# A vision tower with a state-space layer and routed experts: a bias turn, dt's bias, conv taps, square sums and an output projection put in another order

## The chip, the cores and the metric

The kernel runs on one core of one Trainium2 chip. The metric is the device time of one execution in microseconds. Three runs of the kernel before took 129.21 to 129.43 us; their median is 129.32 us.

## The reference

Eight images of 64 patches give 512 tokens. The reference has three parts:

- tokens: five shifted copies of the image are cut into patches, normalised over their features with gamma and beta, and projected to 192 features, plus a bias;
- a state-space layer with a residual: `h = h + attn(layernorm(h))`. Its input projection gives z (384 columns), xBC (512 columns) and dt (6 columns); xBC goes through a causal convolution of four taps and a silu; `dt = softplus(dt + dt_bias)`; the scan over each image gives y; y is gated with silu(z), divided by the root of its mean square and projected back to 192;
- a feed-forward layer with a residual: a router picks one of nine experts for each token; expert 0 runs on all tokens, and the picked one on its own tokens.

What the change touches, cut from the reference:

```python
dt = jax.nn.softplus(zxbcdt[..., D_INNER + CONV_DIM:] + dt_bias)
...
y = y * jax.nn.silu(z)
y = y * jax.lax.rsqrt(jnp.mean(y * y, axis=-1, keepdims=True) + 1e-05) * norm_w
return y @ W_out.T
```

## The kernel before

All the data of the layers stays on the chip. The 512 tokens are four tiles of 128, two tiles to a half. Every engine has its own program, written out by hand in the order of its work, and semaphores tie them together; nothing is reordered by a planner, so an instruction that waits holds up everything behind it on its engine.

**First stretch: from the token projection to the conv.** TensorE projects the tokens of the second half (`project`, L1146, and the sums of squared pixels, `quad`, L1097). Behind that its program reads (L1222 to L1255): `turn(0, ...)` transposes the normalised tokens u of tiles 0 and 1 (L1196); `token_squares(1)` sums the second half's squares (L1137); the expert biases b1 are transposed into bank 0 (L1228); then come four projections of xBC for half 0 (`project_xbc`, L1209), one of z (`project_z`, L1217), the turn of tiles 2 and 3, another z, the projection of dt for all four tiles (L1243), `project_xbc(0, 1)`, the transposition of dt (L1249), and the rest of half 1. Each transposition of u is copied from PSUM to uT by ScalarE (`keep_turned`, L583, two instructions), and the projections of that half wait for both copies (`uT_ready`).

dt has six columns, so its projection works in 32-column tiles of TensorE, one for each tile of tokens, which run beside each other:

```python
for k in range(2):
    for i in range(TILES):
        last = mm(ps[i * QW:(i + 1) * QW, 4, 0:P], win[:, k, DI:DI + QW], uT[0:DH, k, i * P:(i + 1) * P], ...
```

ScalarE's program in this stretch: copy b1 (L603), `last_tap` of three chunks of half 0 (L610), the uT copies of half 1, the copy of dt (L633), `last_tap(0, 1)`, the softplus in three steps (Abs L636, Exp L637, Ln L638 with a table load), then `last_tap` of the other three chunks, and the silus (L620 to L627).

VectorE's program: mean and variance of tiles 2 and 3 (L775 to L785), `centred`, `scaled`, the moments, `conv(0, 0)` (three taps, L833), the normalisation of tiles 2 and 3 (L751), `conv(1, 0)`, `conv(2, 0)`, the addition of dt's bias (L847), `conv(0, 1)`, dt and adt (L851, L853), and the last three chunks' taps. POOL computes the inverse roots (`inverse_root`, L451).

**Second stretch: behind the scan.** TensorE ends the scan (`ssd`, L1291), then does `y_sums(0)` (L1300), output projections 0 and 1 (L1307), `y_sums(1)`, output projections 2 and 3, and the turn of the second norm (L1196). VectorE: `gate(0)` (L886), `add_squares(0)` (L893), `gated_variance(0)` (L902), `gate(1)`, `mixed(0)` (L920), `add_squares(1)`, `mixed(1)`, the moments. ScalarE squares the gated y of each half (`square_gated`, L659). POOL takes the root of each variance.

**The end.** POOL gathers rows and base rows for the eight expert slots (`gather`, L496; `gather_base`, L504) and scatters the results (L511). Behind the scatters it loads how many spare slots are in use (L531), branches on it, and waits for the last scatters to land (L540).

Of the kernel before, what the change touches and what calls it, by code (L numbers as in the profile page):

```python
# [19 lines left out]
P = 128  # L20
# [70 lines left out]
def vit_tower(nc, xT_d, wtok_d, const_d, vec_d, win_d, wout_d, ws_d, b2_d, w1a_d, w1b_d, w2_d, rows_d, base_d, out_d):  # L91
    ctx = ExitStack()
    with ctx:
        def sb(name, shape, dt=FP32):
            return ctx.enter_context(nc.sbuf_tensor(name, shape, dt))

        def sem(name):
            return ctx.enter_context(nc.semaphore(name))
# [72 lines left out]
        dtx = sb("dtx", [P, TILES, NH])  # L171
# [105 lines left out]
        dt_biased = sem("dt_biased")  # L277
# [155 lines left out]
        def _(pool):  # L433
# [87 lines left out]
            for j in range(4):  # L521
                gather_base(j)
            pool.wait_ge(out_stored, 16)
# [6 lines left out]
            pool.wait_ge(overflow_known, 1)  # L530
            spare = pool.value_load(who_i[0:1, OVER:OVER + 1], min_val=0, max_val=OVER)  # L531
# [11 lines left out]
        def _(act):  # L543
            done = [0]

            def link(ins):
                done[0] += 1
                ins.then_inc(act_done, 1)
                act.wait_ge(act_done, done[0])
# [52 lines left out]
            act.wait_ge(b1_turned, 1)  # L602
            act.activation(b1[:], ps[:, 0, 0:NE * FC].rearrange("p (f e) -> p e f", e=NE), ACT.Copy).then_inc(b1_ready, 1)  # L603
# [29 lines left out]
            act.activation(part[:, 0:P], ps[:, 4, 0:P], ACT.Copy).then_inc(dt_copied, 1)  # L633
            last_tap(0, 1)
            act.wait_ge(dt_biased, 1)
            link(act.activation(dta[:], dtx[:], ACT.Abs))  # L636
# [24 lines left out]
            square_gated(0)  # L661
            square_gated(1)
# [56 lines left out]
        def _(dve):  # L719
            done = [0]  # L720

            def link(ins):
                done[0] += 1
                ins.then_inc(dve_done, 1)
                dve.wait_ge(dve_done, done[0])
# [86 lines left out]
            normalise((0, 1), 2, u_ready)  # L812
            token_mean(1)
# [10 lines left out]
            def conv(n, half):  # L824

                c = (n + 3) % NC4
                cols = HALF[half] if n < NC4 - 1 else slice(0, TOKENS)
                dve.wait_ge(last_tap_ready, half * (NC4 - 1) + n + 1)
                for k in range(1, TAPS):
                    w = vec[:, V_CW + c * TAPS + TAPS - 1 - k:V_CW + c * TAPS + TAPS - k]  # L830
                    a3 = acc[:, c, cols].rearrange("p (b l) -> p b l", l=SEQ)[:, :, k:]
                    p3 = ps[:, c, cols].rearrange("p (b l) -> p b l", l=SEQ)[:, :, 0:SEQ - k]
                    ins = dve.scalar_tensor_tensor(a3, p3, w, a3, ALU.mult, ALU.add)  # L833
                    if k < TAPS - 1:
                        link(ins)
                    else:
                        ins.then_inc(conv_ready, 1)

            conv(0, 0)
            normalise((2, 3), 4, u_ready)  # L840
            conv(1, 0)
            conv(2, 0)

            dve.wait_ge(dt_turned, 1)
            dtb = vec[:, V_DTB:V_DTB + NH].unsqueeze(1).to_broadcast([P, TILES, NH])
            dt_rows = ps[:, 4, P:2 * P].rearrange("p (t n) -> p t n", n=QW)[:, :, 0:NH]
            dve.tensor_tensor(dtx[:], dt_rows, dtb, ALU.add).then_inc(dt_biased, 1)  # L847
# [3 lines left out]
            link(dve.scalar_tensor_tensor(dt[:], dtx[:], 0.0, dta[:], ALU.max, ALU.add))  # L851
# [76 lines left out]
            add_squares(0)  # L928
            gated_variance(0)
            gate(1)  # L930
            dve.wait_ge(rstd_ready, 5)
            mixed(0)
            add_squares(1)
# [157 lines left out]
        def _(pe):  # L1091
# [120 lines left out]

            def project_z(c, half):

                cols = HALF[half]
                for k in range(2):
                    last = mm(ps[:, ZB[c], cols], win[:, k, c * P:(c + 1) * P], uT[0:DH, k, cols],  # L1217
                              start=(k == 0), stop=(k == 1))
                if half:
                    last.then_inc(z_ready, 1)  # L1220

            pe.wait_ge(consts_loaded, 16)  # L1222
            turn(0, u_ready, ln1_parts, LN1[0], u_turned)
            pe.wait_ge(csc_ready, 1)
            token_squares(1)
            pe.wait_ge(b1_loaded, 16)
            for f in range(FC):
                last = pe.transpose(ps[:, 0, f * NE:(f + 1) * NE], b1r[:, f * P:(f + 1) * P], ident[0:NE, 0:NE])  # L1228
            last.then_inc(b1_turned, 1)
            pe.wait_ge(win_loaded, 16)  # L1230
            pe.wait_ge(uT_ready[0], 2)
            project_xbc(0, 0)
            pe.wait_ge(b1_ready, 1)
            for n in range(1, NC4):
                project_xbc(n, 0)
            pe.wait_ge(h_ready, TILES)
            project_z(0, 0)
# [3 lines left out]
            for k in range(2):  # L1241
                for i in range(TILES):
                    last = mm(ps[i * QW:(i + 1) * QW, 4, 0:P], win[:, k, DI:DI + QW],  # L1243
                              uT[0:DH, k, i * P:(i + 1) * P], start=(k == 0), stop=(k == 1),
                              skip_group_check=True, tile_position=(0, i * QW))
            last.then_inc(dt_projected, 1)
# [72 lines left out]
            pe.wait_ge(dt_biased, 1)  # L1319
# [17 lines left out]
            ssd(3)  # L1337
            pe.wait_ge(wout_scaled, DC)
            y_sums(0)
            out_projection(0)  # L1340
            out_projection(1)
            y_sums(1)
            out_projection(2)
# [233 lines left out]
```

## Time and profile before

| what | value |
|---|---|
| median of three runs | 129.32 us (129.21 to 129.43) |
| the profiled execution | 129.64 us |
| its span, from the first to the last instruction | 127.7 us |
| mean granted TensorE clock over the span | 0.988 of full speed |
| TensorE busy | 115.5 us (90%) |
| VectorE, ScalarE, POOL busy | 65.9, 51.3, 39.8 us |

Names in the profile: PE is TensorE, PEld its weight load, DVE VectorE, ACT ScalarE, POOL GpSimd, SP SyncE; a "q" behind a name is the engine's queue. L1209 is line 1209 of the kernel. A timeline row gives the start, the time from the first start to the last end of a merged group, the line, the operation, out<-in with shapes, and how many; in brackets the idle time before it and what ended that. One fp32 matmul is two MATMUL instructions. In the chain that ended last each step is followed back to what released it. Only the clock of PE is granted in levels: 1.00 is 2.4 GHz.

### The profile page before, as it was taken

Reading aid. Unit: us, or ns where it says so; the run is one execution under the profiler, and the core shown is the slowest. Engines: PE = TensorE matmul, PEld = TensorE weight load, DVE = VectorE, ACT = ScalarE, POOL = GpSimd, SP = SyncE. Lnnn points to the kernel's source line nnn. Section 1 sums busy time; section 2 is a strip of 40 time slices with the busy share of each in tenths; the row PEclk is TensorE's granted clock in tenths of the full one; section 3 lists DMA queues with packets and bytes.
Section 4 is the critical chain, followed back from the end, with each engine's and each line's share of the span. In section 5 each row is a group of like instructions: output and inputs, shape, how many; then the busy total and the mean of one; then the engine's idle time right before and its main releaser. Section 6 shows DMA issues by size and latency. Waiting matters only on the chain.

```text
span 127.7 us, 2477 instructions
## 1 busy us (share of the span) xinstructions
PE 115.5 (90%) x902; PEld 93.0 (73%) x902; DVE 65.9 (52%) x225; ACT 51.3 (40%) x134; POOL 39.8 (31%) x66
## 2 busy tenths in 40 slices
PE   5966899999999979988898999999999999999930
PEld 2324455977878856877686558999999999999930
DVE  1199991541997894779651867548133023211130
ACT  4144433632435999533103583004613531551300
POOL 7200000220295540002420007872566552333150
PEclk9999999999999999999999999999999999999995
DMA  3999999999999999994004001497552311200010
GB/s 38 362 404 394 350 332 290 264 314 303 322 311 317 306 294 287 297 298 153 0 0 128 0 0 29 114 85 137 152 88 44 64 23 31 46 8 0 4 36 18
DMA packets 13287, 21.23 MB, mean 166 GB/s; under 512 B 1752, under 2 KB 9290, under 8 KB 13274
## 3 DMA queue, kind: packets, MB, share of 16 engines
q1 hardware_dynamic: 11978, 18.95, 48.7%
q0 software_dynamic: 1152, 1.93, 9.2%
q10 hardware_dynamic: 144, 0.17, 1.2%
q8 instruction: 8, 0.13, 0.4%
q14 instruction: 5, 0.04, 0.1%
HBM read 19.51 MB, written 1.97 MB: 168 GB/s over the span
## 4 chain that ended last, share of the span: by engine, by line
PE 67%; DVE 15%; ACT 6%; DMA 5%; issue 2%; POOL 1%; SPq 1%; POOLq 0%
PE ps L1408 13%; PE ps L1395 8%; PE ps L1146 7%; PE ps L1378 6%; PE ps L1399 5%; DVE arena L763 5%; DMA arena<-wtok_dram 5%; PE ps L1359 5%; PE ps L1097 4%; DVE arena L833 4%; PE ps L1209 4%; PE ps L1367 2%; PE ps L1307 2%; PE ps L1196 2%; PE ps L1354 1%
## 5 line engine op out<-in xcount | busy, mean ns | idle before, releaser
L696 ACT ACTIVATE arena<-ps,b 128x128 f32<-128x128 f32 x48 | 13.2, 375 | 28.0 <-PE ps L1399 28.0
L451 POOL TENSOR_TENSOR rstd<-var,minus_half 128x2 f32<-128x2 f32 x8 | 5.5, 697 | 45.5 <-DVE var L785 24.3
L1408 PE MATMUL ps<-w,arena 128*128 128x192 f32 x96 | 17.0, 328 | 0.0
L1066 DVE SCALAR_TENSOR_TENSOR arena<-ps,arena 128x192 f32<-128x192 f32 x8 | 3.3, 418 | 25.3 <-PE ps L1408 21.0
L1408 PEld LDWEIGHTS ps<-w,arena 128*128 128x128 f32 x96 | 15.4, 190 | 0.2
L1146 PE MATMUL ps<-arena 128*128 128x193 f32 (+1 forms) x64 | 13.1, 342 | 2.6 <-DVE arena L763 2.6
L1146 PEld LDWEIGHTS ps<-arena 128*128 128x128 f32 (+1 forms) x64 | 10.2, 189 | 6.5 <-DVE arena L763 4.9
L763 DVE SCALAR_TENSOR_TENSOR arena<-arena,vec 128x192 f32<-128x192 f32 (+1 forms) x31 | 12.5, 418 | 1.6 <-ACT arena L564 0.7
L511 POOL DMA_INDIRECT out<-arena,tok_w x8 | 8.0, 1005 | 15.9 <-DVE arena L1066 14.3
L1395 PE MATMUL ps<-xr,w1a 128*128 128x128 f32 x96 | 12.0, 275 | 0.0
L496 POOL DMA_INDIRECT arena<-expert_rows,tok_u x8 | 7.9, 982 | 13.2 <-DVE tok_u L993 11.1
L1395 PEld LDWEIGHTS ps<-xr,w1a 128*128 128x128 f32 x96 | 11.7, 192 | 0.0
L833 DVE SCALAR_TENSOR_TENSOR arena<-ps,vec,arena 128x252 f32<-128x252 f32 (+5 forms) x21 | 10.5, 510 | 0.9 <-ACT arena L610 0.3
L504 POOL DMA_INDIRECT arena<-token_base,tok_u x8 | 7.7, 959 | 5.5 <-DMA token_base<-h 3.4
L1378 PE MATMUL ps<-w,arena 128*128 128x192 f32 x48 | 8.4, 328 | 0.0
L1378 PEld LDWEIGHTS ps<-w,arena 128*128 128x128 f32 x48 | 7.7, 190 | 0.2 <-issue 0.2
L1209 PE MATMUL ps<-uT,win 96*128 96x256 f32 x32 | 7.5, 385 | 0.0
L1399 PE MATMUL ps<-xr,w1b 64*128 64x128 f32 x96 | 7.5, 289 | 0.0
L564 ACT ACTIVATE arena<-arena,vec 128x192 f32<-128x192 f32 (+1 forms) x8 | 3.7, 457 | 9.3 <-DMA arena<-wtok_dram 9.3
L1097 PE MATMUL ps<-arena,vec 128*32 128x256 f32 (+4 forms) x80 | 7.2, 410 | 0.0
L1359 PE MATMUL ps<-uT,w1a 128*128 128x256 f32 x24 | 6.2, 393 | 0.6 <-DVE uT L926 0.6
L1399 PEld LDWEIGHTS ps<-xr,w1b 64*128 64x128 f32 x96 | 6.0, 187 | 1.0
(182 smaller groups left out, 182.4 us busy)
## 6 DMA issues: line engine op xcount, KB each, us to landing
w<-w_dram SPq DMA_DIRECT2D x9, 576.0 KB, 12.6
w1a<-w1a_dram SPq DMA_DIRECT2D x9, 384.0 KB, 11.0
arena<-wtok_dram SPq DMA_DIRECT2D x7, 480.0 KB, 7.3
w1b<-w1b_dram SPq DMA_DIRECT2D x18, 96.0 KB, 11.2
arena<-xT_dram SPq DMA_DIRECT2D x6, 256.0 KB, 8.6
win<-win_dram SPq DMA_DIRECT2D x1, 676.5 KB, 12.0
token_base<-h SPq DMA_DIRECT2D x4, 96.5 KB, 3.5
expert_rows<-u SPq DMA_DIRECT2D x1, 384.0 KB, 2.6
```

The lines of the kernel that those rows point to most:

```text
L511: pool.indirect_dma_start(out_d, bass.IndirectOffsetOnAxis(ap=tok_w[:, j:j + 1], axis=0), y_s[:, j % 4], None, bounds_check=TOKENS - 1, oo ...
L696: last = act.activation(hT[:, j % 2, f * P:(f + 1) * P], ps[:, l1_bank(j, f), l1_cols(f)], ACT.Gelu, bias=bias[:, f:f + 1])
L763: ins = dve.scalar_tensor_tensor(wc[0:n, t, 0:D], wtok[0:n, t, s], g, wc[0:n, t, 0:D], ALU.mult, ALU.add)
L833: ins = dve.scalar_tensor_tensor(a3, p3, w, a3, ALU.mult, ALU.add)
L1097: return mm(ps[q * QW:q * QW + rows, bank, cols], lhs, rhs, start=(n < QUADS), stop=(n >= total - QUADS), skip_group_check=True, tile_posi ...
L1146: last = mm(ps[:, TB[i], 0:D + 1], xT[0:n, t, i * P:(i + 1) * P], wc[0:n, t], start=(t == 0), stop=(t == KT - 1), skip_group_check=True)
L1209: last = mm(ps[:, c, cols], win[:, k, XC0 + c * P:XC0 + (c + 1) * P], uT[0:DH, k, cols], start=(k == 0), stop=(k == 1))
L1359: mm(ps[:, UB[f], HALF[half]], w1a[:, 0, f * P:(f + 1) * P], uT[:, 0, HALF[half]], start=(half == 0), stop=False, skip_group_check=True)
L1378: last = mm(ps[:, DB[i % 2], 0:D], hT0[:, f, i * P:(i + 1) * P], w2[:, 0, f], start=(f == 0), stop=(f == FC - 1))
L1395: mm(ps[:, l1_bank(j, f), l1_cols(f)], w1a[:, e, f * P:(f + 1) * P], xr[:, j % 2, 0], start=(f < 2), stop=False, skip_group_check=True)
L1399: last = mm(ps[:, l1_bank(j, f), l1_cols(f)], w1b[r, e, f // 2], xr[r, j % 2, 1], start=False, stop=True, skip_group_check=True, tile_posi ...
L1408: last = mm(ps[:, 4 + j % 2, 0:D], hT[:, j % 2, f * P:(f + 1) * P], w2[:, expert(j), f], start=(f == 0), stop=(f == FC - 1))
```

## The change

- TensorE does `token_squares(1)` ahead of `turn(0)`. The transposition of b1 moves from there to behind `ssd(3)`, into bank 3, and its copy on ScalarE to behind `square_gated(0)`; the waits move with it, and the first projection waits for the square rows' copy, which reads bank 0.
- dt's projection is cut in two: `project_dt(0)` for tiles 0 and 1 stands behind the four projections of half 0, `project_dt(1)` where all of it stood.
- dt's bias is added by ScalarE's copy of the turned dt rows, from a column that VectorE makes in two small instructions behind the normalisation of tiles 0 and 1. The addition on VectorE is gone; Abs and dt read PSUM.
- VectorE does the first tap of `conv(0, 0)`, then the normalisation of tiles 2 and 3, then the other two taps.
- Behind the scan TensorE does `out_projection(0)` ahead of `y_sums(0)`; VectorE does `gate(1)` ahead of `gated_variance(0)`, and `add_squares(1)` ahead of `mixed(0)`.
- POOL loads the number of spare slots ahead of its scatters.

```diff
...
         table_out = sb("table_out", [P, 1])
-        dtx = sb("dtx", [P, TILES, NH])
+        dtb_pick = sb("dtb_pick", [P, TILES, NH])
+        dtb_col = sb("dtb_col", [P, 1])
         dta = sb("dta", [P, TILES, NH])
...
         zs_ready = sem("zs_ready")
-        dt_biased = sem("dt_biased")
+        dtb_ready = sem("dtb_ready")
         softplus_ready = sem("softplus_ready")
...
                 gather_base(j)
+            pool.wait_ge(overflow_known, 1)
+            spare = pool.value_load(who_i[0:1, OVER:OVER + 1], min_val=0, max_val=OVER)
             pool.wait_ge(out_stored, 16)
...
             pool.wait_ge(spare_targets_ready, 1)
-            pool.wait_ge(overflow_known, 1)
-            spare = pool.value_load(who_i[0:1, OVER:OVER + 1], min_val=0, max_val=OVER)
             for o in range(OVER):
...
             keep_turned(0)
-            act.wait_ge(b1_turned, 1)
-            act.activation(b1[:], ps[:, 0, 0:NE * FC].rearrange("p (f e) -> p e f", e=NE), ACT.Copy).then_inc(b1_ready, 1)
...
             act.wait_ge(dt_projected, 1)
-            act.activation(part[:, 0:P], ps[:, 4, 0:P], ACT.Copy).then_inc(dt_copied, 1)
+            act.wait_ge(dtb_ready, 1)
+            act.activation(part[:, 0:P], ps[:, 4, 0:P], ACT.Identity, bias=dtb_col[:]).then_inc(dt_copied, 1)
             last_tap(0, 1)
-            act.wait_ge(dt_biased, 1)
-            link(act.activation(dta[:], dtx[:], ACT.Abs))
+            act.wait_ge(dt_turned, 1)
+            dt_rows = ps[:, 4, P:2 * P].rearrange("p (t n) -> p t n", n=QW)[:, :, 0:NH]
+            link(act.activation(dta[:], dt_rows, ACT.Abs))
             link(act.activation(dta[:], dta[:], ACT.Exp, scale=-1.0))
...
             square_gated(0)
+            act.wait_ge(b1_turned, 1)
+            act.activation(b1[:], ps[:, 3, 0:NE * FC].rearrange("p (f e) -> p e f", e=NE), ACT.Copy).then_inc(b1_ready, 1)
             square_gated(1)
...
             normalise((0, 1), 2, u_ready)
+            dve.wait_ge(consts_loaded, 16)
+            own = ident.rearrange("p (t n) -> p t n", n=QW)[:, :, 0:NH]
+            dtb = vec[:, V_DTB:V_DTB + NH].unsqueeze(1).to_broadcast([P, TILES, NH])
+            link(dve.tensor_tensor(dtb_pick[:], own, dtb, ALU.mult))
+            dve.tensor_reduce(dtb_col[:], dtb_pick[:], AX.XY, ALU.add).then_inc(dtb_ready, 1)
             token_mean(1)
...
-            def conv(n, half):
+            def conv(n, half, taps=range(1, TAPS)):
...
                 dve.wait_ge(last_tap_ready, half * (NC4 - 1) + n + 1)
-                for k in range(1, TAPS):
+                for k in taps:
                     w = vec[:, V_CW + c * TAPS + TAPS - 1 - k:V_CW + c * TAPS + TAPS - k]
...
-            conv(0, 0)
+            conv(0, 0, (1,))
             normalise((2, 3), 4, u_ready)
+            conv(0, 0, (2, 3))
             conv(1, 0)
...
-            dve.wait_ge(dt_turned, 1)
-            dtb = vec[:, V_DTB:V_DTB + NH].unsqueeze(1).to_broadcast([P, TILES, NH])
-            dt_rows = ps[:, 4, P:2 * P].rearrange("p (t n) -> p t n", n=QW)[:, :, 0:NH]
-            dve.tensor_tensor(dtx[:], dt_rows, dtb, ALU.add).then_inc(dt_biased, 1)
             conv(0, 1)
...
             dve.wait_ge(a_ready, 1)
-            link(dve.scalar_tensor_tensor(dt[:], dtx[:], 0.0, dta[:], ALU.max, ALU.add))
+            dt_rows = ps[:, 4, P:2 * P].rearrange("p (t n) -> p t n", n=QW)[:, :, 0:NH]
+            link(dve.scalar_tensor_tensor(dt[:], dt_rows, 0.0, dta[:], ALU.max, ALU.add))
             eab = ea[:].unsqueeze(1).to_broadcast([P, TILES, NH])
...
             add_squares(0)
+            gate(1)
             gated_variance(0)
-            gate(1)
+            add_squares(1)
             dve.wait_ge(rstd_ready, 5)
             mixed(0)
-            add_squares(1)
             mixed(1)
...
+            def project_dt(half):
+
+                for k in range(2):
+                    for i in (2 * half, 2 * half + 1):
+                        last = mm(ps[i * QW:(i + 1) * QW, 4, 0:P], win[:, k, DI:DI + QW],
+                                  uT[0:DH, k, i * P:(i + 1) * P], start=(k == 0), stop=(k == 1),
+                                  skip_group_check=True, tile_position=(0, i * QW))
+                return last
+
             def project_z(c, half):
...
             pe.wait_ge(consts_loaded, 16)
-            turn(0, u_ready, ln1_parts, LN1[0], u_turned)
             pe.wait_ge(csc_ready, 1)
             token_squares(1)
-            pe.wait_ge(b1_loaded, 16)
-            for f in range(FC):
-                last = pe.transpose(ps[:, 0, f * NE:(f + 1) * NE], b1r[:, f * P:(f + 1) * P], ident[0:NE, 0:NE])
-            last.then_inc(b1_turned, 1)
+            turn(0, u_ready, ln1_parts, LN1[0], u_turned)
             pe.wait_ge(win_loaded, 16)
             pe.wait_ge(uT_ready[0], 2)
-            project_xbc(0, 0)
-            pe.wait_ge(b1_ready, 1)
-            for n in range(1, NC4):
+            pe.wait_ge(square_rows_copied, 2)
+            for n in range(NC4):
                 project_xbc(n, 0)
             pe.wait_ge(h_ready, TILES)
+            project_dt(0)
             project_z(0, 0)
...
             pe.wait_ge(uT_ready[1], 2)
-            for k in range(2):
-                for i in range(TILES):
-                    last = mm(ps[i * QW:(i + 1) * QW, 4, 0:P], win[:, k, DI:DI + QW],
-                              uT[0:DH, k, i * P:(i + 1) * P], start=(k == 0), stop=(k == 1),
-                              skip_group_check=True, tile_position=(0, i * QW))
-            last.then_inc(dt_projected, 1)
+            project_dt(1).then_inc(dt_projected, 1)
             project_xbc(0, 1)
...
             pe.wait_ge(conv_ready, NC4 + 1)
-            pe.wait_ge(dt_biased, 1)
+            pe.wait_ge(adt_ready, 1)
             segments(0)
...
             ssd(3)
+            pe.wait_ge(b1_loaded, 16)
+            for f in range(FC):
+                last = pe.transpose(ps[:, 3, f * NE:(f + 1) * NE], b1r[:, f * P:(f + 1) * P], ident[0:NE, 0:NE])
+            last.then_inc(b1_turned, 1)
             pe.wait_ge(wout_scaled, DC)
+            out_projection(0)
             y_sums(0)
-            out_projection(0)
             out_projection(1)
             y_sums(1)
+            pe.wait_ge(b1_ready, 1)
             out_projection(2)
...
```

## Rows read from the trace of the kernel before

**Rows 1.** The page's chain that ended last: shares of the span by engine.

```profile
PE 67%; DVE 15%; ACT 6%; DMA 5%; issue 2%; POOL 1%; SPq 1%; POOLq 0%
```

**Rows 2.** The chain in order of time, 31 to 41 us: start us, us, what.

```profile
31.49 0.34 PE ps L1137 x4
31.83 0.47 PE ps L1228 x6
...
32.32 3.69 PE ps L1209 x16
...
38.22 0.57 PE ps L1243 x16
38.79 1.08 PE ps L1209 x4
...
39.89 0.56 ACT arena L610
40.46 0.12 ACT dta L636
```

**Rows 3.** Table by stretches: PE, PEld, DVE, ACT, POOL busy, PEclk, DMA share, GB/s.

```profile
32.32:39.87 7.55, 7.55 (x50) 6.15 (x51) 6.97 (x20) 2.83 (x7) 5.47 (x10) 1.00 1.06 319
...
46.01:63.88 17.87, 15.51 (x193) 12.81 (x193) 13.13 (x36) 9.52 (x21) 2.17 (x4) 1.00 0.77 218
```

**Rows 4.** Timeline of ScalarE: the uT copies. Start us, us, instruction, [idle before <-releaser].

```profile
31.52 0.65 ACT L583 ACTIVATE uT<-ps 96x256 f32<-96x256 f32 x2 [0.88 <-PE ps L1196]
...
37.39 0.65 ACT L583 ACTIVATE uT<-ps 96x256 f32<-96x256 f32 x2 [1.64 <-PE ps L1196]
```

**Rows 5.** Timeline of TensorE where narrow tiles are used.

```profile
8.77 0.82 PE L1097 MATMUL ps<-arena,vec 128*2 128x384 f32 x6
...
12.10 0.33 PE L1146 MATMUL ps<-arena 128*128 128x193 f32 x1
12.36 0.83 PE L1097 MATMUL ps<-arena,vec 128*2 128x384 f32 x8
...
38.15 0.64 PE L1243 MATMUL ps<-uT,win 96*32 96x128 f32 x16
```

**Rows 6.** Timeline of VectorE, 31 to 48 us.

```profile
31.09 0.16 DVE L775 TENSOR_SCALAR neg_mean<-ps 128x2 f32<-128x2 f32 x1 [3.23 <-PE ps L1146]
...
42.84 5.08 DVE L833 SCALAR_TENSOR_TENSOR arena<-ps,vec,arena 128x252 f32<-128x252 f32 x9
```

**Rows 7.** Timeline of all engines, 55 to 60 us.

```profile
55.93 0.89 DVE L893 TENSOR_TENSOR arena<-arena 128x256 f32<-128x256 f32 x2 [0.15 <-ACT arena L659]
...
56.96 0.58 PE L1300 MATMUL ps<-ones,arena 128*128 128x1 f32 x4 [0.56 <-DVE arena L893]
...
57.40 2.20 PE L1307 MATMUL ps<-wout,arena 128*128 128x192 f32 x12
...
57.77 1.09 DVE L886 TENSOR_TENSOR arena<-ps,arena 128x256 f32<-128x256 f32 x3
57.81 0.72 POOL L451 TENSOR_TENSOR rstd<-var,minus_half 128x2 f32<-128x2 f32 x1 [11.69 <-DVE var L902]
58.23 1.08 ACT L659 ACTIVATE arena<-arena 128x256 f32<-128x256 f32 x3 [2.00 <-DVE arena L886]
...
59.89 0.41 DVE L920 SCALAR_TENSOR_TENSOR h<-ps,rstd,h 128x192 f32<-128x192 f32 x1
```

**Rows 8.** Single lines: duration ns min/median/max, first and last start us.

```profile
L531 POOLq TENSOR_LOAD <-who_i x1: 489/489/489, 123.4 to 123.4; - x1
...
L540 POOLq EVENT_SEMAPHORE  x2: 17/30/43, 124.7 to 125.2; - x2
...
L395 SPq DMA_DIRECT2D cst<-const_dram x1: 428/428/428, 12.9 to 12.9; - x1
...
DMA to landing us min/median/max: 8.1/8.1/8.1
```

**Rows 9.** The page's groups: the scatters, busy and mean, idle before, releaser.

```profile
L511 POOL DMA_INDIRECT out<-arena,tok_w x8 | 8.0, 1005 | 15.9 <-DVE arena L1066 14.3
```

## The prediction

> **What bounds the kernel now.** The page's chain of waits comes first: two thirds of the span is TensorE's and 15% VectorE's [rows 1], and the share by engine hides that the change touches two stretches with different limits. So the chain in order of time is read next, around those two. In the first (30 to 52 us) it runs through TensorE's own queue: the square sums of the second half at 31.49, the turn of the expert biases at 31.83, then from 32.32 without a break to the projection that ends at 39.87, and there it passes to ScalarE [rows 2]. The table by stretches confirms it: TensorE is busy 7.55 of 7.55 us there, at a granted clock of 1.00, the 2.4 GHz level [rows 3]. From 39.87 on the path is ScalarE's order: the last tap of the first chunk, then the softplus; VectorE's nine remaining conv taps start at 42.84 and run 5.08 us without a break [rows 2, 6]. Whatever makes the projection that ends at 39.87 later makes all of this later, so this one time decides the first stretch.
>
> One entry of the chain is to be read twice. The bias turn is put on the path (0.47 at 31.83), but the projection behind it needs the two uT copies on ScalarE, which start at 31.52 and end at 32.17 [rows 4]. The bias turn ends at 32.30, the projection begins at 32.32 [rows 2]. How long TensorE takes to wake from such a copy is seen at the next pair: the copies end at 38.04 (37.39 + 0.65), the dt projection starts at 38.15 [rows 4, 5]. So with no bias turn at all the projection would start at about 32.28: it is gated by the copies, and the bias turn fills a hole.
>
> In the second stretch (56 to 63 us) TensorE waits 0.56 us for the first squares' sum; behind it come the row-variance, POOL's root, and VectorE's `mixed` of tiles 0 and 1, the second at 59.89; the second-norm statistics follow from there [rows 7].
>
> **The change part by part.**
>
> *Square sums ahead of the turn.* The work at 31.49 (0.34 us) now stands before the turn of tiles 0 and 1, which the uT copies wait for. The turn ends 0.34 later, the copies start at about 31.86, end at 32.51, and the projection starts at 32.66 and not 32.32: **+0.34**. Bounds: 0 if the turn were not what the copies wait for (their row names it as releaser [rows 4], which excludes that), 0.45 if the joins between the two kinds of work cost 0.1 more; taken 0.34, from its own row.
>
> *Bias turn away from 31.83.* It frees 0.47 of TensorE's time, but that time is now idle waiting for the copies: **0**. What it gives is only cover. Its copy on ScalarE and the wait for it lay beside the first projection: 0.
>
> *dt's projection in two halves.* Before, one group of eight matmuls (sixteen instructions) in four 32-column tiles takes 0.57 [rows 2, 5]. After, there are two groups of four matmuls in two tiles each, the first between the projections. Does half a group take half the time? The rows of the token stage say no: six such instructions in three tiles take 0.82, eight in four tiles 0.83, same columns [rows 5]. Tiles run beside each other; what counts is how many instructions follow each other in one tile, and that stays four (two k-steps, two instructions each). So the first half costs a full 0.57 and the second half 0.57 as before. In front of the first half comes a change of tile form with no wait to hide it: after a full-width matmul of 193 columns at 12.10 the tiled group starts 0.26 later [rows 5], where 3.69/16 = 0.23 for 256 columns [rows 2] makes 0.17 for 193: 0.09 more. Together **+0.66**. Bounds: 0.1 (the halves share the 0.57, only the joins are new) and 0.75 (a second join as dear). I take 0.66 because the three-tile row is the nearest.
> The Trainium skill (TensorEngine Tiling (Array Packing), Tiling Modes) says that changing the tiling mode drains TensorE, which speaks against this edit. By that rule, with the row's 0.09 charged on the way in and out, the edit would cost 0.75 and the whole change 1.1. The rows at 12.10 and 12.36 agree that a change of form costs; the way out is inside the 0.57, which runs to the next projection.
>
> *dt's bias in the row copy.* ScalarE's copy gets a bias; it lies in ScalarE's wait for the projection that ends at 39.87 and stays there. VectorE's add goes. On the chain Abs follows the last tap of 39.89 directly (40.46 [rows 2]), not the add, so its removal gives **0**; at most 0.1. The two new small VectorE instructions, 0.16 each by the one at 31.09, perhaps 0.2, fall into VectorE's idle 3.23 us before 31.09 [rows 6]. They add a wait for the constants, which were issued at 12.9 and landed 8.1 us later [rows 8], at 21: no wait.
>
> *Split first taps; earlier variance.* With the square sums first VectorE's variance of tiles 2 and 3 comes earlier, and with one tap ahead of it in place of three so does the normalisation. But TensorE reaches the turn of these tiles by its own queue, without a gap [rows 3], and now reaches it later: **0**. The taps themselves are the same work; the chunk that waits for the first of them is now a microsecond later, so they stay covered. The segments' new wait (for adt in place of the add) is met before the nine taps start at 42.84, and is asked for behind the state products, which need those taps: 0.
>
> First stretch: 0.34 + 0.66 = 1.00 later at the handover to ScalarE, so 40.9; VectorE's nine taps start near 43.8.
>
> *Second stretch.* TensorE's idle 0.56 (56.40 to 56.96 [rows 7]) takes the bias turn, 0.5 us. Then output projection 0 goes first (six of the twelve instructions that take 2.20, about 1.0), and the first square sums begin near 57.96 and not 56.96: 1.0 later. In exchange VectorE's second gate (1.09) no longer waits for them: it starts at 56.8, when the first adds end (55.93 + 0.89), in place of 57.77, ScalarE's squares at 57.2 and not 58.23. Behind the late sums stand, on VectorE, the variance (0.16 like its kind, to 58.7), the second pair of square adds (0.89 as the first, to 59.65) and `mixed` 0 and 1; POOL's root (0.72, to 59.5) lies beside the adds. `mixed` 1 starts near 59.90; before 59.89. What was won on the squares is spent on the sums: **0**. Bounds: -0.3 (TensorE's second sums, which may start 0.3 earlier, if they were what decides) and +0.3 (every tenth by which the bias turn or output projection 0 is slower passes straight through). I take 0.
>
> *POOL's register load ahead of the scatters.* At the end it starts at 123.4 and takes 0.49, but POOL's last waits are met at 124.7 and 125.2 [rows 8], when the last scatter lands; the load lies beside that. **0**. Where it is moved to, ahead of the first scatter, it may hold that one up; POOL then idles 14.3 us in all for VectorE's results between the eight scatters [rows 9] and catches up.
>
> Sum: +1.0 us. The profiled execution took 129.64, the median of the runs is 129.32; a difference carries over, so 129.32 + 1.0 = **130.3** for the median.
>
> **Rivals.**
> *A. The halves share the work* (2 x 0.29 plus joins of 0.2). For it: half the instructions. Against: three tiles cost what four cost [rows 5]. Then 0.34 + 0.2 = 0.54: 129.9.
> *B. The second stretch turns late.* The first square sums now hang behind the bias turn and a projection, and VectorE stands in order behind them. Each tenth by which they start after 57.96 goes to the end; with 0.3 more: 130.6. Against: the parts are priced from rows of the same shape.
> *C. Faster: the chain taken literally.* If the projection at 32.32 were held by TensorE's own queue, the bias turn's 0.47 would leave the path, the swap would only reorder, and the halves would add 0.2 of joins; with the 0.3 that the second square sums can start earlier: -0.57, so 128.75. It decides at 32.2: it needs the uT copies to be done before the bias turn would be, without the swap costing anything. Against: the copies end at 32.17 and wait for the very turn that is now later [rows 4].
> *D. No change.* The later projection would have to be covered by something else ending at 39.9 to 42.8; ScalarE's and VectorE's rows show no such slack, since nine taps start right behind ScalarE [rows 2, 6]: 129.3.
>
> **How the numbers follow.** The forecast 0.55, A 0.16, B 0.13, C 0.08, D 0.08. A difference under 0.2% (0.26 us) can hardly be told from none. Faster is C, 0.08; within 0.2% is D, 0.08; slower is the rest, 0.84. The range leaves out C and D and takes in A with a little less, and B: 129.7 to 130.7.
>
> **What would show it.** In the profile of the changed kernel: TensorE idle 0.7 to 0.8 us behind the turn, until about 32.65, with the clock still at 1.00 as in the last stretch with holes [rows 3]; two groups of eight instructions on the dt line, each near 0.57 to the next start; the projection ahead of the softplus ending near 40.9; VectorE's nine taps near 43.8; and from there every stage about 1.0 later, `mixed` 1 at 60.9. The prediction is wrong if the first projection starts before 32.5, if a half takes 0.3, or if the shift at 43.8 is gone again by 61.

## The result and the profile after

The changed kernel takes **130.44 us** (median of four runs, 130.32 to 130.62); the kernel before took 129.27 beside it (129.21 to 129.43). The ratio is 1.009, 95% interval 1.0073 to 1.0108: slower, by 1.17 us. Its profiled execution took 130.53, with a span of 128.7, against 129.64 and 127.7 before.

The share of TensorE on the path went up and VectorE's down (before: [rows 1]). From the page of the changed kernel, chain that ended last:

```profile
PE 69%; DVE 13%; ACT 6%; DMA 4%; issue 2%; POOL 2%; SPq 1%; POOLq 0%; DVEq 0%
```

Where the time went stands in the chain in order of time (start us, us, what), the counterpart of [rows 2]:

```profile
30.00 0.85 PE ps L1152 x4
30.86 0.34 PE ps L1143 x4
31.20 0.48 PE ps L1202 x4
31.68 0.79 issue
32.47 3.69 PE ps L1215 x16
36.16 0.56 PE ps L1223 x8
36.72 1.06 PE ps L1232 x4
37.78 0.44 PE ps L1202 x4
38.22 0.86 PE ps L1232 x4
39.08 0.56 PE ps L1223 x8
39.64 1.07 PE ps L1215 x4
40.72 0.02 issue
40.74 0.56 ACT arena L609
```

The square sums (L1143) now precede the turn (L1202), and behind the turn TensorE stands idle for 0.79 us. The timelines of the same stretch name what it waits for: the turn ends, ScalarE copies, and the projection begins 0.11 us after the copies (31.71 + 0.65 = 32.36), as the dt projection does in [rows 4, 5]. Here only rows of TensorE, ScalarE and VectorE that bear on this are shown; in the timelines of all engines further down, rows of the weight load (PEld) and of DMA issue are left out without a mark.

```profile
30.69 0.50 PE L1143 MATMUL ps<-mean,square_rows 128*128 128x1 f32 x4
31.06 0.62 PE L1202 MATMUL ps<-cst,u 128*96 128x128 f32 x4
31.71 0.65 ACT L584 ACTIVATE uT<-ps 96x256 f32<-96x256 f32 x2 [1.26 <-PE ps L1202]
32.47 3.69 PE L1215 MATMUL ps<-uT,win 96*128 96x256 f32 x16 [0.79 <-issue]
...
43.67 5.08 DVE L841 SCALAR_TENSOR_TENSOR arena<-ps,vec,arena 128x252 f32<-128x252 f32 x9
```

The table by stretches (us; then PE, PEld, DVE, ACT, POOL busy; PEclk, DMA share, GB/s) shows the hole in its first row, 0.82 busy of 1.61, at a granted clock of 1.00, and behind it a TensorE that is never idle, as in [rows 3], but now for 8.25 us (32.47 to 40.72; the window of the row ends at ScalarE's start) and not 7.55:

```profile
30.86:32.47 1.61, 0.82 (x9) 0.60 (x8) 1.29 (x6) 0.65 (x2) 0.69 (x1) 1.00 1.03 339
32.47:40.74 8.27, 8.27 (x50) 6.48 (x51) 6.41 (x18) 2.71 (x6) 5.07 (x9) 1.00 1.07 309
```

One correction is needed before two profiled executions are compared: the token stage ended at 30.86 after (30.00 0.85 above) and at 31.05 before, though nothing in it was changed. From the chain of the kernel before, where each row lasts until the next one starts:

```profile
24.28 2.62 PE ps L1146 x16
...
27.47 2.16 PE ps L1146 x12
...
30.20 0.85 PE ps L1146 x4
31.05 0.44 PE ps L1196 x4
```

Counted from the end of the token stage, in us (`mixed(1)` of the changed kernel starts 0.33 behind `mixed(0)`, at 60.80):

| | before | after | difference |
|---|---|---|---|
| first projection starts | 1.27 | 1.61 | +0.34 |
| ScalarE starts behind the projections | 8.84 | 9.88 | +1.04 |
| VectorE's nine taps start | 11.79 | 12.81 | +1.02 |
| `mixed(1)` starts | 28.84 | 29.94 | +1.10 |
| end of the span | 96.7 | 97.8 | +1.1 |

Nearly everything that is lost is lost by 40.74, and nothing is given back. The second stretch, behind the scan, adds 0.08 (1.02 at the taps, 1.10 at `mixed(1)`). Its timeline in the changed kernel, for [rows 7]:

```profile
56.75 0.89 DVE L899 TENSOR_TENSOR arena<-arena 128x256 f32<-128x256 f32 x2 [0.15 <-ACT arena L660]
...
57.16 0.53 PE L1346 MATMUL ps<-cst,b1r 9*128 9x9 f32 x6
57.55 1.08 DVE L892 TENSOR_TENSOR arena<-ps,arena 128x256 f32<-128x256 f32 x3
57.62 1.24 PE L1313 MATMUL ps<-wout,arena 128*128 128x192 f32 x6
...
58.70 0.50 PE L1306 MATMUL ps<-ones,arena 128*128 128x1 f32 x4
...
59.24 0.16 DVE L908 TENSOR_SCALAR var<-ps 128x2 f32<-128x2 f32 x1 [0.61 <-PE ps L1306]
59.43 0.88 DVE L899 TENSOR_TENSOR arena<-arena 128x256 f32<-128x256 f32 x2
59.48 0.96 POOL L452 TENSOR_TENSOR rstd<-var,minus_half 128x2 f32<-128x2 f32 x1 [12.52 <-DVE var L908]
...
60.47 0.74 DVE L926 SCALAR_TENSOR_TENSOR h<-ps,rstd,h 128x192 f32<-128x192 f32 x2 [0.15 <-POOL rstd L452]
```

TensorE has no hole left ahead of the sums. The second gate (L892) starts right behind the first square adds, and the sums (L1306) come behind the bias turn and output projection 0. POOL's root takes 0.96 and not the 0.72 of [rows 7].

### The profile page after: what moved, and what is told of

Its sections match the earlier page's. It is cut to its first block, busy times and chain, and to the rows that moved or that the text cites. A ratio compares the mean times of both kernels' runs of the same rounds, so it can differ in the third digit from the quotient of the medians.

```text
span 128.7 us, 2480 instructions
## 1 busy us (share of the span) xinstructions
PE 116.8 (91%) x902; PEld 93.2 (72%) x902; DVE 66.1 (51%) x226; ACT 51.4 (40%) x134; POOL 40.1 (31%) x66
## 4 chain that ended last, share of the span: by engine, by line
PE 69%; DVE 13%; ACT 6%; DMA 4%; issue 2%; POOL 2%; SPq 1%; POOLq 0%; DVEq 0%
PE ps L1419 12%; PE ps L1406 8%; PE ps L1152 7%; PE ps L1389 6%; PE ps L1410 5%; DVE arena L766 5%; PE ps L1370 5%; DMA arena<-wtok_dram 4%; PE ps L1103 4%; DVE arena L841 4%; PE ps L1215 4%; PE ps L1378 2%; PE ps L1202 2%; PE ps L1232 1%; PE ps L1365 1%
## 5 line engine op out<-in xcount | busy, mean ns | idle before, releaser
L1215 PEld LDWEIGHTS ps<-uT,win 96*128 96x128 f32 x32 | 5.8, 190 | 2.0 <-issue 1.0
```

The costliest lines, as they stand in the source:

```text
L1215: last = mm(ps[:, c, cols], win[:, k, XC0 + c * P:XC0 + (c + 1) * P], uT[0:DH, k, cols], start=(k == 0), stop=(k == 1))
```

## The experiments

The theory: the swap of square sums and turn costs 0.34, the halves of the dt projection cost 0.66, all the rest nothing. The rivals are those of the prediction: shared halves (A), a late second stretch (B), a bias turn that was on the path (C). Each kernel ran in five rounds (that of run 7 in three) beside the kernel before on the same chip; ratios are to that one.

**1. The swap undone.**

```diff
-            token_squares(1)
             turn(0, u_ready, ln1_parts, LN1[0], u_turned)
+            token_squares(1)
```

> The changed kernel with the turn of tiles 0 and 1 ahead of the square sums again; all else stays. The forecast's reasoning: the uT copies start 0.34 us earlier, the first projection starts some 0.35 us earlier, and the whole is 130.1 us (from 130.44), with VectorE's nine taps 0.35 earlier than in the changed kernel. Rival C (TensorE's own queue, not the copies, held the projection): the order of the two makes no difference, 130.4 us. A third: without the earlier variance the turn of tiles 2 and 3 waits for VectorE and takes the gain back, 130.3 to 130.4 us.

It took 130.03 us (129.91 to 130.24), ratio 1.0055 (1.0035 to 1.0075): 0.41 less than the changed kernel. In its trace the first projection starts 1.22 behind the token stage, where the changed kernel has 1.61 and the kernel before 1.27. So undoing the swap gives 0.39 in the rows and 0.41 in the medians, near the 0.34 forecast.

**2. The dt projection in one piece again.**

```diff
-            project_dt(0)
             project_z(0, 0)
...
-            project_dt(1).then_inc(dt_projected, 1)
+            project_dt().then_inc(dt_projected, 1)
```

> The changed kernel with dt's projection in one group of four tiles, where it stood before; all else stays. The forecast's reasoning: a group of two tiles costs as much as one of four, and its joins on top, so one group less saves 0.66 us: 129.8 us. Rival A (the halves share the work): only the joins are saved, 0.2 us: 130.2 us. A third: the turn of tiles 2 and 3, which TensorE reaches 0.66 us earlier, now waits for VectorE's normalisation and part of the gain is lost, 129.9 to 130.1 us; the trace would show TensorE idle ahead of that turn.

129.69 us (129.40 to 129.99), ratio 1.0027 (1.0013 to 1.0041): 0.75 less than the changed kernel. TensorE's stretch from the first projection on takes 7.51 on the chain (32.25 to 39.76), 0.74 less than the 8.25 above.

**3. Both undone**, the other edits kept.

> The changed kernel with both of these undone: turn ahead of the square sums and dt in one group; the other edits stay. The forecast's reasoning: the two account for 1.0 of the 1.17 us, and what is left, the second stretch, is within 0.2 us of the kernel before: 129.3 to 129.5 us. If they are not independent, or another edit costs more (the second stretch, or VectorE's two new instructions), it is above 129.6 us.

129.28 us (128.96 to 130.03), ratio 1.0002 (0.9985 to 1.0018). The two add up (0.41 + 0.75 = 1.16, and 130.44 - 129.28 = 1.16), and the remaining edits together are worth nothing that the interval of 0.2 us to either side can show. In the rows they move 0.1 and take it back: from the end of the token stage the nine taps start at 11.68 and `mixed(1)` at 28.82, where the kernel before has 11.79 and 28.84.

**4. The halves side by side.** Does a half cost 0.56 because two tiles take as long as four, or because it stands alone?

```diff
-            project_dt(0)
             project_z(0, 0)
             turn(1, u_ready, ln1_parts, LN1[1], u_turned, TOKENS // 2)
             project_z(1, 0)
             pe.wait_ge(uT_ready[1], 2)
+            project_dt(0)
             project_dt(1).then_inc(dt_projected, 1)
```

> The changed kernel with the two halves of dt's projection one directly behind the other, where the whole stood. The forecast's reasoning (each half takes its four rounds, whatever the number of tiles): two groups still cost 0.9 to 1.0 us of TensorE together in place of 0.57, only the join between them is saved: 130.2 to 130.35 us. Rival A (work shared in proportion to the instructions, the joins are the cost): two groups side by side cost 0.57 to 0.6 together, and the time is that of the kernel with one group, 129.7 us.

129.72 us (129.53 to 130.11), ratio 1.0033 (1.002 to 1.0046): as fast as one piece (129.69), so what was expected was wrong by half a microsecond. TensorE's timeline in this kernel:

```profile
38.18 0.66 PE L1223 MATMUL ps<-uT,win 96*32 96x128 f32 x16
38.77 1.13 PE L1215 MATMUL ps<-uT,win 96*128 96x256 f32 x4
```

Both halves take 0.59 to the next start, the whole of [rows 5] had 0.57 on the chain. The second half does not wait for the first to end: it works in the other two tiles, beside it. A half costs 0.56 only where no work for the other tiles stands next to it, and the change put a projection, a turn and another projection between the halves.

**5. The kernel before without the bias turn.** The six transpositions are taken out, and ScalarE's copy reads a tile of ones instead, so the expert biases are left out of the result; the rest is the kernel before.

> The kernel before without the six transpositions of the expert biases on TensorE; ScalarE fills b1 with ones in their place, so the experts' biases are left out of the result's values. The forecast's reasoning: the transpositions fill a hole that ends with the uT copies, so the first projection starts within 0.05 us of 32.32 as before and the time is that of the kernel before, 129.2 to 129.3 us. Rival C (the chain taken literally): the projection starts 0.47 us earlier and the time is 128.8 us.

129.33 us (129.04 to 129.54), ratio 0.9998 (0.9986 to 1.001). Its TensorE timeline:

```profile
31.11 0.50 PE L1136 MATMUL ps<-mean,square_rows 128*128 128x1 f32 x4
32.10 2.18 PE L1208 MATMUL ps<-uT,win 96*128 96x256 f32 x9 [0.49 <-ACT uT L583]
```

Where the bias turn stood there is now an idle 0.49 us that ScalarE's uT copies end, and the projection starts 1.27 behind the token stage, exactly as before. Rival C falls.

**6. The first square sums ahead of output projection 0 again.**

```diff
-            out_projection(0)
             y_sums(0)
+            out_projection(0)
```

> The changed kernel with y_sums(0) ahead of out_projection(0) again; VectorE's new order and the bias turn behind the scan stay. The theory now: in the changed kernel the second stretch hangs on the first square sums, which start 1.1 us behind the scan's end because the bias turn and output projection 0 stand ahead of them; the early squares are won and then spent on that wait. With the sums ahead of the projection the root comes about 1 us earlier and the second `mixed` waits for output projection 1 alone: some 0.45 us earlier, 130.0 us (from 130.44). Rival: the second stretch hangs on something else (TensorE's last projections, or the squares on ScalarE), and the order makes no difference: 130.4 us.

130.23 us (129.88 to 130.5), ratio 1.0071 (1.0049 to 1.0094). The median is 0.2 below that of the changed kernel, which the two intervals don't part; the rows do. From the end of the token stage (30.90) `mixed(1)` starts at 29.59 and not at 29.94: 0.35 earlier, where 0.45 was expected. From the timeline of all engines:

```profile
57.82 0.58 PE L1306 MATMUL ps<-ones,arena 128*128 128x1 f32 x4
...
58.26 2.20 PE L1313 MATMUL ps<-wout,arena 128*128 128x192 f32 x12
58.59 0.15 DVE L908 TENSOR_SCALAR var<-ps 128x2 f32<-128x2 f32 x1
58.81 0.72 POOL L452 TENSOR_TENSOR rstd<-var,minus_half 128x2 f32<-128x2 f32 x1 [11.82 <-DVE var L908]
58.89 0.89 DVE L899 TENSOR_TENSOR arena<-arena 128x256 f32<-128x256 f32 x2 [0.16 <-ACT arena L660]
...
60.49 0.42 DVE L926 SCALAR_TENSOR_TENSOR h<-ps,rstd,h 128x192 f32<-128x192 f32 x1 [0.39 <-PE ps L1313]
```

The root is early, but `mixed(1)` (60.49) then waits 0.39 for output projection 1, which stands behind the bias turn and the sums on TensorE. The bound has passed from VectorE's order to TensorE's.

**7. Why 0.96?** In this trace the root takes 0.72, though the same square adds (L899) run beside it. They start 0.08 after the root here and 0.05 ahead of it in the changed kernel. So one small VectorE instruction is put between, in the changed kernel:

```diff
             gated_variance(0)
+            dve.tensor_scalar(dtb_pick[:, 0, 0:2], ps[:, SUMS[0], 0:2], 1.0 / DI, EPS, ALU.mult, ALU.add)
             add_squares(1)
```

> the changed kernel with one more small VectorE instruction between gated_variance(0) and add_squares(1) (the variance once more, into a scratch tile), so that the square adds start 0.16 later, behind the start of POOL's root and not 0.05 ahead of it. In eight traces the root takes 0.72 where it starts ahead of the adds and 0.96 where the adds, each with two inputs in SBUF, start first. Theory: the adds that start first keep the root from its data. Then the root takes 0.72 again and ends 0.24 earlier after the variance; the adds still last 0.88; mixed(0) starts right behind the adds, within 0.1 of the changed kernel's place, so the time stays 130.4 within 0.2. Rival: the 0.96 comes from something else (the order of the reads, the other engines): the root stays at 0.96, and mixed(0) is 0 to 0.05 later.

From the timeline of all engines:

```profile
59.33 0.16 DVE L937 TENSOR_SCALAR dtb_pick<-ps 128x2 f32<-128x2 f32 x1
59.37 0.72 POOL L452 TENSOR_TENSOR rstd<-var,minus_half 128x2 f32<-128x2 f32 x1 [12.53 <-DVE var L908]
59.41 0.90 DVE L899 TENSOR_TENSOR arena<-arena 128x256 f32<-128x256 f32 x2
60.22 0.73 DVE L926 SCALAR_TENSOR_TENSOR h<-ps,rstd,h 128x192 f32<-128x192 f32 x2
```

The adds start 0.04 behind the root, and the root takes 0.72 again. `mixed(0)` starts 0.85 behind the root and not 0.99, although VectorE has one instruction more. The time, 130.22 us (130.03 to 130.54), ratio 1.0068 (1.0045 to 1.009), can't be told from the changed kernel's; the verdict rests on the rows.

**8. The turn early.** The chain says that the first projection waits for the turn and two copies. So the turn of tiles 0 and 1 is moved into the token stage, ahead of the last square sums and the last projection, its copies ahead of the square rows' copy; the dt projection is whole and `y_sums(0)` first.

```diff
             for t in range(QUADS, KT - 1):
                 project(t, (2, 3))
+            pe.wait_ge(consts_loaded, 16)
+            turn(0, u_ready, ln1_parts, LN1[0], u_turned)
             square_sums(range(QUADS, KT), 1).then_inc(square_rows_ready, 1)
...
-            pe.wait_ge(consts_loaded, 16)
...
-            turn(0, u_ready, ln1_parts, LN1[0], u_turned)
...
-            keep_square_rows(1)
             keep_turned(0)
+            keep_square_rows(1)
```

> A version built on the findings: the changed kernel with dt in one group, y_sums(0) ahead of out_projection(0), and the turn of tiles 0 and 1 earlier, in the middle of the second half's token projection, with its uT copies ahead of the second copy of the square rows. Theory: the first projection is then held by TensorE's own queue and not by the copies, so that the bias turn's absence there and the early square sums now pay: the projection starts 0.4 us earlier relative to the token projection than in the kernel before, the second stretch gains 0.4: 128.4 to 128.6 us. Rival: the turn of tiles 2 and 3 or ScalarE takes one of the two gains back: 128.8 to 129.0 us.

**128.64 us** (128.41 to 128.94), ratio 0.9947 (0.9927 to 0.9968): faster than both kernels. Its timeline:

```profile
29.20 0.60 PE L1194 MATMUL ps<-cst,u 128*96 128x128 f32 x4
...
29.84 0.65 ACT L584 ACTIVATE uT<-ps 96x256 f32<-96x256 f32 x2 [3.56 <-PE ps L1194]
...
31.06 0.50 PE L1143 MATMUL ps<-mean,square_rows 128*128 128x1 f32 x4
...
31.42 3.70 PE L1217 MATMUL ps<-uT,win 96*128 96x256 f32 x16
...
39.17 0.56 ACT L609 ACTIVATE arena<-ps,vec 128x256 f32<-128x256 f32 x1 [0.66 <-PE ps L1217]
...
58.88 0.42 DVE L926 SCALAR_TENSOR_TENSOR h<-ps,rstd,h 128x192 f32<-128x192 f32 x1 [0.39 <-PE ps L1312]
```

The copies end at 30.49, beside token work, and the projection starts behind the square sums with no wait, 0.20 behind the token stage. That stage now holds the turn and is 0.44 longer, so what is won is counted from its group of twelve projections, which stands ahead of the turn (27.20 here, 27.47 before): ScalarE starts at 11.97 behind it and not at 12.42, 0.45 earlier, and from there to `mixed(1)` it is 19.71 and not 20.00. So about 0.45 comes from the first stretch and about 0.29 from the second, where the sums stand first as in run 6.

**9. The same with the first three taps together**, ahead of the normalisation, as the kernel before has them.

```diff
-            conv(0, 0, (1,))
+            conv(0, 0)
             normalise((2, 3), 4, u_ready)
-            conv(0, 0, (2, 3))
```

> The same version with the three taps of the first chunk together ahead of the normalisation of tiles 2 and 3, as in the kernel before. Theory: splitting the taps gave nothing in the changed kernel because TensorE reached the turn of these tiles late; where it comes early, the turn waits for the normalisation, and whole taps put it about 0.5 to 0.8 us later: TensorE idle ahead of that turn, 129.0 to 129.3 us. Rival: the turn is covered here too, no difference from the version with the taps split.

129.31 us (128.95 to 129.44), ratio 0.9993 (0.9982 to 1.0005), 0.67 more than with the taps split. TensorE now waits at the turn of tiles 2 and 3:

```profile
36.41 0.82 PE L1193 MATMUL ps<-cst,u 128*96 128x128 f32 x4 [0.28 <-DVE u L754]
```

From the token stage's end this turn starts at 5.04 (at 4.64 with the taps split), which shows 0.40 of the 0.67; the rest was not followed. In the changed kernel the normalisation of these tiles ends at 35.79 and the turn starts only at 37.62, so there the split can't help. It pays once TensorE comes early enough to wait for the normalisation.

**10. and 11. The bias turn moved on.** Kernel 8 again, with the bias turn behind the turn of the second norm, where TensorE idles 0.8 us: in 10 with the sums first, in 11 with output projection 0 first.

```diff
...
-            for f in range(FC):
-                last = pe.transpose(ps[:, 3, f * NE:(f + 1) * NE], b1r[:, f * P:(f + 1) * P], ident[0:NE, 0:NE])
...
             turn(0, u2_ready, turn_parts, TURN, u2_turned)
...
+            for f in range(FC):
+                last = pe.transpose(ps[:, UB[3], 256 + f * NE:256 + (f + 1) * NE], b1r[:, f * P:(f + 1) * P], ident[0:NE, 0:NE])
...
```

Its copy on ScalarE and the waits for both move with it.

> e5 with the bias turn (and its copy) moved a third time, behind the turn of the second norm's first half, where TensorE idles 0.8 us for the copies; y_sums(0) first. If the bias turn behind the scan only fills TensorE's wait for the first square adds (in e5 these end at 56.07 and the sums start at 56.21, the bias turn having ended at 56.12), the sums start at 56.2 again, mixed(1) at 58.9, and the time is 128.6 within 0.2. If the bias turn was what held the sums, they start 0.1 or more earlier and the time is 128.4 or less. If the new place isn't free, hidden0's first matmul (63.11 in e5) is 0.3 to 0.5 later: 129.

> the same with output projection 0 ahead of y_sums(0), the changed kernel's order, now with no bias turn in front of it. Theory: that order failed in the changed kernel because bias turn and output projection 0 together (1.6 us) are more than TensorE's wait of 0.56; alone, output projection 0 starts at 55.5 and costs the sums about 0.4 (56.65), but output projection 1 ends 0.5 earlier, so mixed(1), which waits for it in e5 (0.39 us), starts at 58.4 to 58.5 and not 58.88: 128.2 to 128.3. Rival: the sums decide whatever stands before them: mixed(1) 0.4 later or unchanged, 128.6 to 129.0.

They took 128.60 us (128.43 to 128.75), ratio 0.9933 (0.9914 to 0.9953), and 128.59 us (128.25 to 128.92), ratio 0.9934 (0.9912 to 0.9957), beside 129.51 for the kernel before: no different from kernel 8. With the sums first they start at 56.17 and `mixed(1)` at 58.84, as expected: behind the scan, too, the bias turn only fills a hole. With output projection 0 first, `mixed(1)` was expected at 58.4 to 58.5 and stands at 58.81. Its timeline:

```profile
55.22 0.89 DVE L899 TENSOR_TENSOR arena<-arena 128x256 f32<-128x256 f32 x2 [0.15 <-ACT arena L660]
...
56.71 0.50 PE L1305 MATMUL ps<-ones,arena 128*128 128x1 f32 x4
...
57.44 0.88 DVE L899 TENSOR_TENSOR arena<-arena 128x256 f32<-128x256 f32 x2
...
57.48 0.96 POOL L452 TENSOR_TENSOR rstd<-var,minus_half 128x2 f32<-128x2 f32 x1 [12.06 <-DVE var L908]
...
58.48 0.74 DVE L926 SCALAR_TENSOR_TENSOR h<-ps,rstd,h 128x192 f32<-128x192 f32 x2 [0.15 <-POOL rstd L452]
```

The sums are 0.5 later, and the adds start 0.04 ahead of the root, which takes 0.96 once more and ends at 58.44. With 0.72 it would have ended at 58.20, but the adds hold VectorE until 58.32: this order had little over 0.1 to win.

## Why the prediction was right, and where it was not exact

- **Square sums ahead of the turn, +0.34.** Measured +0.34 from the kernel before to the changed one, and 0.39 in the rows and 0.41 in the medians by run 1. The hit to the hundredth is luck: by the prediction's own steps the copies end at 32.51 and the projection follows 0.11 later, at 32.62, which makes 0.30; the rest came because the turn takes 0.48 behind the square sums and 0.44 ahead of them. The reading of the uT copies as the gate [rows 4] was the step that decided the sign, and run 5 shows it directly.
- **Bias turn away, 0.** Shown by run 5 in the first stretch. Run 10 shows that behind the scan, too, its length is hidden where the sums come first. In the change's own order, output projection 0 first, it is not hidden. Counted from the end of the first square adds, the sums start at 1.06 in the changed kernel (57.64, 58.70) and at 0.60 in run 11 (56.11, 56.71), which has this order without the bias turn; `mixed(1)` starts at 3.16 and 2.70. So the new place costs 0.46 there, and the reordering around it wins most of that back: from ScalarE's start to `mixed(1)` run 11 takes 19.59, the kernel before 20.00 and the changed kernel 20.06. The prediction has this in its sum for the second stretch, as the 0.5 that fills TensorE's wait.
- **dt in halves, +0.66.** Measured +0.70 in the trace (1.04 - 0.34) and 0.75 by run 2. The two halves take 0.56 each on the chain, so 0.55 more than the whole's 0.57, nearly the 0.57 taken. The join was mis-sized and misplaced: the step charged 0.09 on the way in. On the chain the xBC projections ahead of the first half take 3.69, as ahead of a z projection before [rows 2]; the z behind the half takes 1.06, the other z 0.86. So the join is paid on the way out, and is 0.20; the turn and the groups behind it take 0.05 less, and 0.70 is left. The chain of the kernel before had it already: sixteen instructions of L1146 behind full-width work take 2.62, 0.16 each, though narrow tiles follow, while twelve and four of them behind narrow tiles take 2.16 and 0.85, each about 0.2 more than at 0.16. The 0.09 was read from one instruction, at 12.10. What the Trainium skill says (TensorEngine Tiling (Array Packing), Tiling Modes), that a change of tiling mode drains TensorE, agrees in kind with these 0.20 on the way out; on the way in the 3.69 shows none.
- **The reason given for it** was too wide. "Two tiles take what four take" holds for a group that stands alone; run 4 shows that groups in different tiles, one right behind the other, run together. Rival A was wrong for this change only because of what stands between the halves.
- **dt's bias, taps, variance, register load, 0.** Run 3 bounds them together at 1.0002 (0.9985 to 1.0018). It does not part them.
- **Second stretch, 0.** It came out at +0.08 by the trace. One step was added up wrongly: from 59.65, where the second adds were to end, to 59.90 the sum leaves `mixed(0)` 0.25, and from its start to that of `mixed(1)` it takes 0.33, so the prediction's own rows give 59.98, or +0.09. Another was wrong in kind: "POOL's root (0.72, to 59.5) lies beside the adds". Beside adds that start first it takes 0.96; with the root at 0.72 (run 7) `mixed(0)` came 0.14 sooner behind it. That `mixed(0)` still came where it was put is luck: counted from the first adds (56.75 for 55.93), the second adds ended 0.16 sooner than forecast and the root 0.12 later.
- **The sum, +1.0.** Measured +1.17 between the medians and +0.9 between the profiled executions, whose token stages differ by 0.19. The terms as the rows show them, 0.34, 0.70 and 0.08, add up to 1.12.

## What to carry to other kernels

An entry on the chain that fills a wait for another engine is not worth its length: look what the instruction behind it needs, and when that came. In a queue that works in order, put the work that others wait for first, and filler behind it; here the swap did the opposite. Run 8, with the turn early, the taps split and the sums first behind the scan, won 0.7 us against the kernel before, about 0.45 of it in the first stretch and 0.29 in the second. Work in narrow tiles should stand together with work for the other tiles; split in time, each part costs the whole.

## What was not expected of the hardware

- **Groups in different narrow tiles overlap even when issued one after the other**: two groups of eight instructions in two tiles each take 0.59 together, 0.56 each when apart.
- **POOL is held up by VectorE's two-input instructions, by order of start.** Across the twelve profiled kernels and the one before, the root of the first pair behind the scan takes 0.72 where it starts ahead of the square adds and 0.96 where they start 0.04 to 0.05 ahead of it. The gates, which read one input from PSUM, do not do this: in [rows 7] a gate started 0.04 ahead of a root of 0.72. The Trainium skill (SBUF — State Buffer, SBUF: two separate sides) has the rule: VectorE with two inputs in SBUF and GpSimd share a port, which the one that starts first keeps. The rows show one direction of it: where the adds start first, the root takes 0.24 longer. The other they don't show: where the root starts first, the adds take 0.88 to 0.90, as they do ahead of it (0.88 to 0.89), so VectorE is not seen to wait.
- **A copy with a bias column takes ScalarE 0.09 us longer**: the copy of dt's rows takes 0.37 with it and 0.28 without. Its function changed too, from Copy to Identity; no run parts the two.
- Left open: in kernel 8 TensorE's first matmul behind the idle 0.8 us of the second norm started 0.27 later than in kernel 10, where the bias turn filled most of that wait (63.11 and 62.84, of which 0.04 was there at the copies); the medians, 128.64 and 128.60, do not show it.
